# Layer 1 edge stage: row steps of the query expansion spread through VectorE's program, decays of seven heads in PSUM, the scan split in two

## The edit

The eight row steps of the next chunk no longer stand in one block. One follows the second product, one each stands after the reduction, after the maximum's scan and after the two subtractions of the logits, one before the outer product, one after the first product, one between the two parts of the sum's scan, and one behind it. The first product now comes before the sum, and the query rows are loaded earlier in the queue. The decays of heads 0 to 6 (112 rows) go to PSUM, in one copy where there were two; those of head 7 and of the eight denominators stay in SBUF (24 rows), in one copy too. ScalarE therefore writes the decays after the store of an earlier chunk's rows, once the scan before is done. The scan runs in two parts: 24 rows, then 112.

```diff
                     self.MSG = (self.wide("MSG", R) if layer > 1 else sb("MSG", [P, R, 1 + C], F32, ctx))
-                self.DEC = self.pair("DEC", [P, R, 1 + C])
+                if layer == 1:
+                    decays = ctx.enter_context(nc.psum_tensor(unique("DECAYS"), [P, 1024], F32))
+                    self.DEC = [decays[:, 0:112 * (1 + C)].rearrange("p (r j) -> p r j", j=1 + C),
+                                sb("DEC_REST", [P, R - 112, 1 + C], F32, ctx)]
+                else:
+                    self.DEC = self.pair("DEC", [P, R, 1 + C])
                 self.OUT = self.pair("OUT", [P, C, R + H])
...
+                    if self.layer == 1:
+                        return
...
+                                wait(sp, q_steps, (t - 1) * (C - 1) + 1)
+                                wait(sp, asked, t - 1)
+                            sp.dma_start(Q[b][:, :, :], row_view(spread_q, t)).then_inc(q_in[b], 16)
+                            if not first:
                                 wait(sp, made, t * 2 - 1)
                             sp.dma_start(SH_LAST[:, :], ea9t[bass.ds(t, 1), 0, 4 * C * P:5 * C * P]
                                          .to_broadcast([P, C * P])).then_inc(last_in, 16)
                             if not first:
                                 wait(sp, col_used, t * 2 - 2)
                             sp.dma_start(WKV[b][:, :, :], row_view(wkv_tab, t)).then_inc(wkv_in[b], 16)
-                            if not first:
-                                wait(sp, q_expanded, t)
-                                wait(sp, asked, t - 1)
-                            sp.dma_start(Q[b][:, :, :], row_view(spread_q, t)).then_inc(q_in[b], 16)
...
+                            wait(pool, rest_scanned, t)
...
+                        def decays(t, b):
+                            wait(act, e.exps_ready, t + 1)
+                            wait(act, e.scanned, t)
+                            decay = e.EX[b][:, 0, :, :]
+                            nc.scalar.activation(e.DEC[0][:, :, 1:1 + C].rearrange("p (h c) j -> p h c j", c=CH),
+                                                 decay[:, 0:7, :].unsqueeze(2).to_broadcast([P, 7, CH, C]), ACT.Copy)\
+                              .then_inc(e.decays_ready, 1)
+                            nc.scalar.activation(e.DEC[1][:, 0:CH, 1:1 + C],
+                                                 decay[:, 7:8, :].to_broadcast([P, CH, C]), ACT.Copy)\
+                              .then_inc(e.decays_ready, 1)
+                            nc.scalar.activation(e.DEC[1][:, CH:CH + 8, 1:1 + C], decay, ACT.Copy)\
+                              .then_inc(e.decays_ready, 1)
...
+                                wait(act, rest_scanned, t - 1)
                                 e.store_rows(act, t - 2, n - 1, b, t < 4)
                             if t >= 1:
+                                decays(t - 1, 1 - b)
                                 send_weights(t - 1, 1 - b)
...
-                        def outer(t, n, b, first):
-
-                            wait(v, sh_in[b], (n + 1) * 32)
-                            if not first:
+                        def outer_last(t):
+
+                            if not isinstance(t, int) or t > 0:
                                 wait(v, col_done, t * 2 - 2)
                             wait(v, turned, t + 1)
                             wait(v, last_in, (t + 1) * 16)
                             wait(v, split, t)
                             nc.vector.tensor_tensor(LAST[:, :], XT[:, :], SH_LAST[:, :], ALU.mult)\
                               .then_inc(made, 1)
+
+                        def outer(n, b):
+
+                            wait(v, sh_in[b], (n + 1) * 32)
                             nc.vector.tensor_tensor(XF[b][:, 0:4, :], XT[:, :].unsqueeze(1).to_broadcast([P, 4, C * P]),
                                                     SHB[b][:, 0:4, :], ALU.mult).then_inc(made, 1)
 
@@ -1439,28 +1470,31 @@
 
                             if which == 0:
                                 wait(v, asked, t + 1)
+                                if not isinstance(t, int) or t >= 2:
+                                    wait(v, weighted, t - 1)
                             four = slice(4 * which, 4 * which + 4)
                             wait(v, col_done, t * 2 + (which + 1))
                             nc.vector.tensor_tensor(RW[b][:, four, :],
                                                     COLS[which][:, :].rearrange("p (c n) -> p c n", c=4),
                                                     WKV[b][:, four, :], ALU.mult).then_inc(col_used, 1)
 
-                        def expand_q(t, n, b, first):
-
-                            st = Steps(v, q_steps, t * (C - 1))
-                            if first:
-                                wait(v, first_q_in, 16)
-                            wait(v, q_in[b], (n + 1) * 16)
-                            wait(v, flagged, t + 1)
-                            row = FIRST_Q[:, :] if first else Q[1 - b][:, C - 1, :]
-                            for j in range(C):
-                                ins = nc.vector.scalar_tensor_tensor(out=Q[b][:, j, :], in0=row,
-                                                                     scalar=SAME_HERE[b][:, j:j + 1],
-                                                                     in1=Q[b][:, j, :], op0=ALU.mult, op1=ALU.add)
-                                row = Q[b][:, j, :]
-                                if j < C - 1:
-                                    st.then(ins)
-                            ins.then_inc(q_expanded, 1)
+                        def row_step(t, n, b, j):
+
+                            if j == 0:
+                                wait(v, q_in[b], (n + 1) * 16)
+                                wait(v, flagged, t + 1)
+                                if isinstance(t, int) and t == 0:
+                                    wait(v, first_q_in, 16)
+                                    row = FIRST_Q[:, :]
+                                else:
+                                    wait(v, q_expanded, t)
+                                    row = Q[1 - b][:, C - 1, :]
+                            else:
+                                wait(v, q_steps, t * (C - 1) + j)
+                                row = Q[b][:, j - 1, :]
+                            nc.vector.scalar_tensor_tensor(out=Q[b][:, j, :], in0=row, scalar=SAME_HERE[b][:, j:j + 1],
+                                                           in1=Q[b][:, j, :], op0=ALU.mult, op1=ALU.add)\
+                              .then_inc(q_steps if j < C - 1 else q_expanded, 1)
 
                         def ask(t, n, b):
                             wait(v, wkv_in[b], (n + 1) * 16)
@@ -1468,53 +1502,89 @@
                             nc.vector.tensor_tensor(WKV[b][:, :, 0:128], WKV[b][:, :, 0:128], Q[b][:, :, :], ALU.mult)\
                               .then_inc(asked, 1)
 
-                        def logits(t, n, b, first):
-                            st = Steps(v, e.a_steps, t * 4)
+                        def logits(t, n, b, first, beside):
+                            flat = lambda ap: ap.rearrange("p h j -> p (h j)")
+                            MS = e.MS[b]
                             wait(v, col_used, (t + 1) * 2)
                             if not first:
                                 wait(v, e.args_ready, t)
-                            st.do(nc.vector.tensor_reduce(e.LG[:, :, 1:1 + C].rearrange("p h j -> p j h"),
-                                                          RW[b][:, :, 0:128].rearrange("p j (h c) -> p j h c", c=CH),
-                                                          AX.X, ALU.add))
+                            nc.vector.tensor_reduce(e.LG[:, :, 1:1 + C].rearrange("p h j -> p j h"),
+                                                    RW[b][:, :, 0:128].rearrange("p j (h c) -> p j h c", c=CH),
+                                                    AX.X, ALU.add).then_inc(reduced, 1)
+                            beside(1)
+                            wait(v, reduced, t + 1)
                             wait(v, broken, t + 1)
-                            e.maxima(v, st, t, n, b, first)
-                            assert st.n == 4, st.n
-
-                        def sums(t, n, b, first):
-                            wait(v, e.decays_ready, t * 2 + 2)
+                            wait(v, e.max_carried, t)
+                            if not first:
+                                wait(v, e.copied_out, t - 1)
+                            nc.vector.tensor_tensor_scan(flat(MS[:, :, :]), flat(e.BR[:, :, :]), flat(e.LG[:, :, :]),
+                                                         0.0, ALU.add, ALU.max).then_inc(maxed, 1)
+                            beside(2)
+                            wait(v, maxed, t + 1)
+                            if not first:
+                                wait(v, e.exps_ready, t)
```

(64 more changed lines are left out.)

## The computation

```python
q = (tfn_features @ Wq).reshape(n, H, DQK)              # H = 8, DQK = DV = 16
k = tensor_product(x_dst, edge_sh, wk, Cqk).reshape(-1, H, DQK)   # sum over 9 harmonics of
v = tensor_product(x_dst, edge_sh, wv, Cv).reshape(-1, H, DV)     # sh[:, s] * (x_e @ C[:, s, :]), times w
attn = jnp.einsum('ehd,ehd->eh', q[edge_src], k)
amax = jax.ops.segment_max(attn, edge_src, num_segments=n)
ex = jnp.exp(attn - amax[edge_src])
denom = jax.ops.segment_sum(ex, edge_src, num_segments=n)
alpha = ex / (denom[edge_src] + 1e-16)
upd = jax.ops.segment_sum(v * alpha[..., None], edge_src, num_segments=n)
```

## Baseline

| what | value |
|---|---|
| time, median of 3 runs | 5541.78 us (5535.75 to 5542.93) |
| profiled execution's own time, its span | 5538.3 us, 5536.5 us |
| busy over the whole span | PE 49%, DVE 67%, ACT 35%, POOL 72% |
| L1435 outer product, 4096 elements a partition | x98, mean 4415 ns |
| L1491 scan, 1224 elements | x98, mean 3282 ns |
| L1457 row step, 128 elements | x783, mean 351 ns |
| L1444 product, 1024 elements | x196, mean 1221 ns |
| L1315 gather of one column (L772 from kv_tab, another layer: 943 ns) | x784, mean 1297 ns |
| L1300 messages, L1292 low part, on GpSimd | x98 each, mean 2903 ns and 2370 ns |

### Profiler output for the unedited kernel

How to read it: one execution, slowest core, us unless ns; L and a number is a source line. 1 busy time by engine, 2 the same in 40 slices (tenths; PEclk the granted TensorE clock), 3 DMA queues, 4 the chain that set the end, 5 groups by cost and what they waited for, 6 DMA issues and landing times. The chain is left out here.

```text
span 5536.5 us, 48725 instructions
## 1 busy us (share of the span) xinstructions
PE 2686.0 (49%) x12353; PEld 2156.0 (39%) x12353; DVE 3714.6 (67%) x5208; ACT 1939.4 (35%) x3077; POOL 4005.5 (72%) x3569
## 2 busy tenths in 40 slices
PE   1777776745999999999999530000001610000001
PEld 0444444434888888888888530000000410000001
DVE  3888888864999999999999656666665532222223
ACT  0666666641333333333333222222222311111111
POOL 4777777755888888888888457777776057777774
PEclk8899989977999999999999755555555865555555
DMA  7777777745777777777778333333333632222221
GB/s 287 251 259 259 256 257 258 257 154 207 299 286 298 294 286 299 291 290 300 292 289 301 114 90 107 109 106 107 108 107 88 282 138 55 53 55 55 53 55 44
DMA packets 393535, 1064.64 MB, mean 192 GB/s; under 512 B 140390, under 2 KB 163490, under 8 KB 352228
## 3 DMA queue, kind: packets, MB, share of 16 engines
q1 hardware_dynamic: 229156, 753.21, 36.8%
q0 software_dynamic: 107840, 167.64, 11.8%
q10 hardware_dynamic: 56448, 142.93, 6.8%
HBM read 671.77 MB, written 391.75 MB: 192 GB/s over the span
## 5 line engine op out<-in xcount | busy, mean ns | idle before, releaser
L1348 PE MATMUL COLS<-CF,XF 128*128 128x256 f32 x6272 | 1490.2, 381 | 8.0 <-DVE XF L1435 7.5
L1348 PEld LDWEIGHTS COLS<-CF,XF 128*128 128x128 f32 x6272 | 1140.0, 191 | 131.4 <-DVE XF L1435 7.9
L1315 POOL DMA_INDIRECT G<-x_tab,SRC x784 | 1016.6, 1297 | 233.4 <-issue 203.1
L772 POOL DMA_INDIRECT G<-rel_tab,IDX_rel x784 | 739.8, 944 | 387.0 <-issue 249.0
L1615 PE MATMUL CP<-IDENT,LROW 128*68 128x128 f32 (+1 forms) x12 | 3.4, 422 | 2041.9 <-DVE SM L1736 2041.9
L772 POOL DMA_INDIRECT G<-xl_tab,IDX_src x784 | 778.1, 992 | 259.1 <-issue 249.7
L886 ACT ACTIVATE OUT<-SC 128x576 f32<-128x576 f32 (+3 forms) x392 | 572.6, 1461 | 1073.2 <-DVE SC L832 914.2
L772 POOL DMA_INDIRECT G<-kv_tab,IDX_src x784 | 739.7, 943 | 250.6 <-issue 249.7
L1615 PEld LDWEIGHTS CP<-IDENT,LROW 128*68 128x68 f32 (+1 forms) x12 | 1.5, 158 | 2042.9 <-DVE SM L1736 2042.8
L825 DVE TENSOR_TENSOR MSG<-G,EW 128x512 f32<-128x512 f32 x98 | 100.0, 1020 | 733.8 <-DMA G<-rel_tab,IDX_rel 724.6
L996 PE MATMUL WK<-W,HT 128*128 128x256 f32 x1568 | 451.0, 415 | 0.0
(11 more groups left out here) (252 smaller groups left out, 5685.5 us busy)
## 6 DMA issues: line engine op xcount, KB each, us to landing
SHB<-ea9t SPq DMA_DIRECT2D x196, 1024.0 KB, 9.9
wkv_tab<-WKV SPq DMA_DIRECT2D x98, 1024.0 KB, 7.6
WKV<-wkv_tab SPq DMA_DIRECT2D x98, 1024.0 KB, 5.1
scan<-OUT ACTq DMA_DIRECT2D x196, 288.0 KB, 2.5
scan<-OUT ACTq DMA_DIRECT2D x98, 576.0 KB, 2.9
rel_tab<-YS SPq DMA_DIRECT2D x25, 2048.0 KB, 7.4
RAW<-spread SPq DMA_DIRECT2D x196, 256.0 KB
spread_q<-ZQ SPq DMA_DIRECT2D x98, 512.0 KB
```

The source lines that it names most:

```text
L772: pool.indirect_dma_start(out=self.G[g][b][:, c, :], out_offset=None, in_=tab, in_offset=bass.IndirectOffsetOnAxis(ap=self.IDX[which][b][: ...
L1315: pool.indirect_dma_start(out=e.G[0][b][:, col, :], out_offset=None, in_=x1_tab, in_offset=bass.IndirectOffsetOnAxis(ap=SRC[:, at:at + 1], ...
L1348: nc.tensor.matmul(acc, XF[b][:, k, edges_], CF[:, k, :], start=(k == 0), stop=False)
```

## On the chip

The edit saved 2.6% of the run time.

The changed kernel takes 5400.12 us (median of 4 runs, 5395.06 to 5401.9) against 5542.33 us for the kernel before (median of 4, one run more than in the table): a ratio of 0.9739, 95% interval 0.9727 to 0.9751, or 142 us less. The span of the profiled execution fell from 5536.5 to 5393.3 us. Nearly all of it lies in the stage that was changed: from the first to the last outer product it lasted 1753.9 us before (1318.0 to 3071.9) and 1611.4 us after (1313.4 to 2924.7). Over 97 intervals that is 18.08 us a chunk before and 16.61 after.

The account below looks back on a forecast made before the run. TensorE was taken to bound, at 16.8 to 17.0 us a chunk instead of 17.9: about 1.05 us times 98 chunks, or 103 us, less a little at the stage's ends, giving 5440 us, range 5410 to 5500.

Parts of the forecast that it names:

- TensorE bounds after the change: Layer 1's edge stage: once VectorE and GpSimd gain, TensorE sets the pace, its share being 16.6 of 17.9 us a chunk.
- 16.8 to 17.0 us a chunk: Expected chunk time in layer 1's edge stage after the change, against 17.9 us before: about 1.05 us less.
- Row steps: some 1.7 us less for VectorE: Eight row steps, 3.06 us in a block: spreading saves 1.4 us, and filling gaps of the logits' chain some 0.3 more.
- The scan shorter because its decays are in PSUM: 2.9 instead of 3.3 us: VectorE's sum scan: 1008 elements with decays in PSUM need about 2.3 us, the 216 left in SBUF 0.6.
- GpSimd gains some 2 us: Gathers beside the scan: a scan with a PSUM operand no longer holds up GpSimd's gather, some 2 us gained.
- The other side, a loop over the single copy of the decays: Scan, store, decays, messages and next scan chained, costing 0.5 us a chunk beyond the saving: 5590 us; chance of slower 0.06.

## Afterwards

### Why the prediction was wrong

The direction and the bounding engine were right, and so was the worth of the row steps to VectorE. The time, 5400 us, lies below the range because the sum was too small: it forecast 103 us, and 142 were gained. The scan's share came out by luck.

- **TensorE bounds after the change.** Said, and so: TensorE is busy for 200 of 200 us, and VectorE waits 0.9 us a chunk for it. This is why the changed kernel stops at 16.61 us a chunk.
- **The step that failed: "16.8 to 17.0 us a chunk", and 17.9 before.** The prediction had worked out TensorE's own share of a chunk as 16.6 us and then put 0.2 to 0.4 us on top of it, for which it had no row. A chunk measured 16.58 us in the median and 16.61 in the mean: nothing comes on top when the other engines have slack (VectorE 0.9 us, GpSimd 0.5 us). And the old chunk was read from one pair of scans, 17.9; the mean of the stage was 18.08. So the difference was 1.47 us a chunk and not 1.05. Of the 0.42 us between, 0.24 are the addition on top of TensorE and 0.18 the old chunk; over the stage that is 41 us, about the 39 by which the gain was short.
- **Row steps: some 1.7 us less for VectorE.** Right in size. Four steps now stand in the chain of the logits, which from the reduction to the outer product grew from 2.45 to 2.83 us, so they cost 0.38 us together; the other four cost 1.19; in the block the eight took 3.16 with the gap behind them. With the block put back and all else as changed (the query load at its old place too), a chunk took 17.33 us, against 16.61 less the 0.89 of waiting, 15.72, in the changed kernel: 1.61 us. Of that only 0.71 us a chunk counted, 69 us over the stage (1680.6 us long against 1611.4); the rest is VectorE's waiting for TensorE.
- **The scan shorter because its decays are in PSUM: 2.9 instead of 3.3 us.** The number came out (0.60 and 2.25), the reason did not. With the same decays in SBUF the two parts took 0.60 and 2.25 too. The old scan of 3.28 us was a free one of 2.70, held for 0.58 by GpSimd's low part (its subtraction of two SBUF tensors), which was still running when the scan began. With the first product put in front of the undivided scan, that scan took 2.70 us in the median. The row that the prediction scaled from, 1.39 us for 612 elements, is a mean of two shapes; the one of 612 took 1.43.
- **GpSimd gains some 2 us.** Right: the mean gather fell from 1297 to 1063 ns, 1.9 us a chunk. But it was worth less in time than it looks. With the decays in PSUM, so the gathers beside the scan free, but the row steps in the block, the stage was only 11 us shorter than with the decays in SBUF and the block (1680.6 against 1691.9), because VectorE's 17.33 us a chunk then bound.
- **The other side, a loop over the single copy of the decays.** It did not come: VectorE's only wait of size is for TensorE's columns.

The main cause of the 142 us: a chunk fell from 18.08 us, in which VectorE and GpSimd held each other up, to 16.61 us, TensorE's own work. Before, the two were tied in one loop. From the end of GpSimd's low part the scan ran on for 2.57 us, and the gather that it held ended 0.80 us later, in 93 chunks to within 0.01 us. From such an end GpSimd worked through its other gathers and the messages with no wait above the usual 0.30 us between gathers, six pauses apart, and its next low part ended 14.7 us later in the mean. The sum is 18.1 us, the old chunk. In the changed kernel the low part meets the scan in no chunk. Three steps took the loop apart, read from the length of the stage, which fell from 1753.9 to 1611.4 us:

- The scan in two parts and the product ahead of it, with the row steps in a block and all decays in SBUF, gave 62 us (1691.9); the split alone made the whole kernel 0.79% faster, the order alone 0.33%. With both, the low part met the scan in three chunks only. The prediction did not count this at all. It left VectorE's own 17.4 us a chunk as the bound.
- Spreading the row steps besides, decays still in SBUF, brought VectorE under TensorE's 16.58 us, and most chunks ran at that. But it gave 20 us only (1671.5): six times, 14 chunks apart, GpSimd paused for some 2 us, its gathers landed behind a burst of loads, and TensorE stood still for some 7 us and then worked at half its clock for a while. These six places cost 10 us each.
- The decays in PSUM took these six away, the last 60 us (1611.4): gathers beside the scan are free, and GpSimd has the slack to take its pauses, which stand at the same gathers in the changed kernel (1.15 to 1.42 us).

Added singly to the split and the order, spreading gave 20 us and PSUM 11; together they gave 80, since each alone leaves another bound standing. So the gain is VectorE's shorter chunk, with GpSimd freed to follow, down to TensorE's own 16.6 us.

Open: why GpSimd pauses at these six gathers was not found. All 784 gathers are in the trace, so it is no missing gather. The spreading alone on the old, undivided scan was not run, nor the decays in PSUM alone on it, and the earlier place of the query load was only undone together with the spreading, so its share is not known. And the order does nothing in the changed kernel (5396.4 us with it put back), so its 0.33% counts only while the scan can be held.

### What to carry to other kernels

When the trace shows an engine's own work per stage and the change frees every other engine from it, take that work as the new time, and widen the range for a wait only where a row shows one that stays. Read the old period from the first and last of a stage, not from one pair. An instruction whose shortest, mean and longest times differ (2.70, 3.28, 4.51 us for one shape) may be held: find what it meets before pricing an edit of its operands. Where a few chunks are much longer than the rest, count how far apart they are; the six here came every 14 chunks, at a pause that all eight kernels have. Two edits that each relieve a different engine may show their worth only together.

### What the runs showed of the hardware

- The hold between VectorE and GpSimd goes both ways. A scan with both inputs in SBUF held a gather to 0.80 us after its own end (3.21 us instead of 0.95), and GpSimd's subtraction of two SBUF tensors held the scan (3.28 us in the mean instead of 2.70). The Trainium skill, SBUF — State Buffer, section "Who interferes with whom", also tells of a probe in which `tensor_tensor` did not stall a DMA; here the query product, a `tensor_tensor` on two SBUF tiles, did: the gather beside it took 1.91 us in the changed kernel and ended 0.82 us after the product.
- A scan with one operand in PSUM is no faster than with both in SBUF where nothing holds it: 2247 ns in PSUM, 2248 ns in SBUF for 1008 elements.
- A row step that waits for the one just before it costs 0.39 us; one between other instructions costs 0.1 to 0.26, and 0.43 where the query product waits for it. The Trainium skill, VectorE: DVE Perf Modes, section "The DRAIN you can't avoid", reports that a semaphore after each of eight copies cost nothing over one after the last. The steps here signal a semaphore in either place, and what differs is whether the next instruction reads their result; no run here takes the semaphores out.
- A gather that is issued with a burst of large loads can land 7 us late, where the DMA engines' share was 1.00. After that pause the granted clock was 0.50, the lower level of 1.2 GHz, and eight transposes took 1.96 us instead of 1.04.
- In each of the eight traces GpSimd stood idle before the same six gathers of the stage, 112 gathers apart, for 1.06 us (the scan put back ahead of the product) to 3.51 us (the split alone), where 0.30 us is usual. No wait that the profile shows ends these pauses.
